# First stage of a transformer layer in groups of four row tiles, with features on partitions and the normalization's subtraction and scaling on GpSimd

**Profile.** The page is one execution under the profiler, slowest core; times in us unless marked ns, Lnnn a source line. Parts: engine busy times, 40 slices in busy tenths (PEclk is TensorE's granted clock), DMA queues, the critical chain, the costliest instruction groups (busy, mean ns, idle before and its releaser), DMA issues.

```text
span 665.5 us, 9076 instructions; the slowest of 8 cores (659.4 to 665.5 us)
## 1 busy us (share of the span) xinstructions
PE 543.2 (82%) x3024; PEld 273.8 (41%) x3024; DVE 391.1 (59%) x707; ACT 394.9 (59%) x604; POOL 37.6 (6%) x56
## 2 busy tenths in 40 slices
PE   0055666658299999999999999996899999999974
PEld 0044444445034444444444444443344444444432
DVE  0575555662736666666666666358275675675633
ACT  0067777775299999999999999912123223223211
POOL 8700000000510000000000000000000000000000
PEclk9998666775599999999999999997899999999978
DMA  8844343310399998000000000260030330110111
GB/s 178 132 126 134 121 127 128 128 63 2 52 152 169 170 168 116 0 1 1 1 0 1 1 0 24 104 191 0 1 124 4 128 121 6 64 64 1 64 64 64
DMA packets 14622, 49.81 MB, mean 75 GB/s; under 512 B 6576, under 2 KB 6576, under 8 KB 10608
## 3 DMA queue, kind: packets, MB, share of 16 engines
q0 software_dynamic: 9232, 15.67, 15.9%
q1 hardware_dynamic: 5344, 33.56, 14.7%
HBM read 56.50 MB, written 8.39 MB: 98 GB/s over the span
## 4 chain that ended last, share of the span: by engine, by line
PE 71%; DVE 9%; ACT 9%; issue 6%; DMA 3%; DVEq 0%; ACTq 0%; POOL 0%; POOLq 0%
PE psS L484 17%; PE psF L575 17%; PE psO L497 16%; PE psW L542 7%; DMA wqbaug_b<-wqbaug 3%; PE psC L378 3%; PE psP L363 2%; ACT lnb L650 2%; DVE st L801 2%; PE psPr L440 1%; PE psPr L453 1%; DVE slab L821 1%; PE psPr L474 1%; PE psF L588 1%; PE psF L585 1%
## 5 line engine op out<-in xcount | busy, mean ns | idle before, releaser
L710 ACT ACTIVATE eS<-psS 128x1024 bf16<-128x1024 f32 x256 | 244.5, 1028 | 19.2 <-PE psS L484 17.0
L484 PE MATMUL psS<-QX,cT 128*128 128x512 bf16 x512 | 153.8, 383 | 1.7 <-DVE QX L877 1.7
L497 PE MATMUL psO<-eS,V 128*65 128x512 bf16 x512 | 152.1, 379 | 0.6 <-ACT eS L710 0.6
L575 PE MATMUL psF<-Wt,lnT 128*128 128x512 bf16 x512 | 120.1, 391 | 3.9 <-DVE xr L1027 3.8
L363 PE MATMUL psP<-ident_b,lnb 128*128 128x128 bf16 x256 | 28.4, 272 | 82.1 <-ACT lnb L650 43.6
L497 PEld LDWEIGHTS psO<-eS,V 128*65 128x65 bf16 x512 | 56.9, 111 | 59.8 <-DVE O_s L885 3.9
L575 PEld LDWEIGHTS psF<-Wt,lnT 128*128 128x128 bf16 x512 | 50.6, 100 | 65.5 <-issue 11.2
L484 PEld LDWEIGHTS psS<-QX,cT 128*128 128x128 bf16 x512 | 41.6, 98 | 50.4 <-ACT eS L710 29.1
L363 PEld LDWEIGHTS psP<-ident_b,lnb 128*128 128x128 bf16 x256 | 20.5, 120 | 94.7 <-issue 94.6
L1010 DVE BATCH_NORM_STATS2 st6f<-psF 128x6 f32<-128x512 f32 x32 | 21.5, 693 | 58.0 <-PE psF L588 58.0
L542 PE MATMUL psW<-wo_b,woL 128*128 128x512 bf16 x224 | 50.0, 379 | 3.4 <-ACT a_sb L744 3.4
(11 more groups left out here) (119 smaller groups left out, 558.2 us busy)
## 6 DMA issues: line engine op xcount, KB each, us to landing
xtmp<-x_full SPq DMA_DIRECT2D x16, 1024.0 KB, 6.1
Wt<-wt POOLq DMA_DIRECT2D x16, 512.0 KB, 53.9
xr<-x_full SPq DMA_DIRECT2D x8, 1024.0 KB, 6.7
out<-xr SPq DMA_DIRECT2D x7, 1024.0 KB, 4.1
wo_b<-wo POOLq DMA_DIRECT2D x1, 4096.0 KB, 31.6
out<-xr SPq DMA_DIRECT2D x4, 256.0 KB, 2.5
wqkva_b<-wqkva POOLq DMA_DIRECT2D x1, 768.0 KB, 16.1
agw_b<-agw POOLq DMA_DIRECT2D x1, 544.0 KB, 77.1
```

What stands on the lines that cost most here:

```text
L484: mm = te.matmul(psS[g % 2][:, c * 512:(c + 1) * 512], cT[:, kt * 128:(kt + 1) * 128], QX[h % 2][:, c * 512:(c + 1) * 512], start=True, st ...
L497: mm = te.matmul(psO[i % 3][0:65, :], Vsb[kt][:, h * 65:(h + 1) * 65], eS[g % NE][:, c * 512:(c + 1) * 512], start=(kt == 0), stop=(kt == ...
L575: te.matmul(psF[:, c * 512:(c + 1) * 512], lnT2[q % 2][:, t * 128:(t + 1) * 128], Wt_sb[t][:, c * 512:(c + 1) * 512], start=(t == 0), stop ...
L710: ac.activation(eS[g % NE][:, :], psS[g % 2][:, :], AF.Exp, scale=SCALE).then_inc(a_exp, 1)._wait_ge(t_S, g + 1)
```

**Old kernel.**

| | before |
|---|---|
| time, median of 3 runs | 666.87 us (665.58 to 667.29) |
| profiled execution, time | 667.01 us |
| its span, slowest core | 665.5 us |
| span of the 8 cores | 659.4 to 665.5 us |
| granted TensorE clock, mean of a core | 0.916 to 0.923 |
| busy share PE, DVE, ACT, POOL | 82%, 59%, 59%, 6% |
| exponentials of attention (L710), x256 | 244.5 us, 1028 ns each |

**Task.**

```python
x = x + layernorm(attn(layernorm(x)))
x = x + layernorm(ffn(layernorm(x)))

def attn(h):                              # 16 heads
    q = rms_norm(h @ wq_a) @ wq_b         # 2048 -> 64 -> 16 * (64 + 64 rotary)
    ckv, k_pe = split(h @ wkv_a)          # 2048 -> 64 latent + 64 rotary, one for all heads
    k_nope, v = split(rms_norm(ckv) @ wkv_b)
    q_pe, k_pe = rope(q_pe), rope(k_pe)
    return softmax([q_nope, q_pe] @ [k_nope, k_pe].T / sqrt(128)) @ v @ wo

def ffn(h):                               # 2048 -> 2048, with 8 low-rank experts of rank 16
    return h @ W.T + b + top-2 of 8 gated (h @ A_e.T @ B_e.T)
```

**Modification.** Row tiles are handled in groups of four. GpSimd makes `(x - mean) * rstd` in one `tensor_scalar` for a tile; x has six buffers and the normalized tile three. All transposes of a tile go to two 1024-wide tiles in PSUM, which ScalarE alone evicts, in two pieces. For a group of 512 rows the weights are now the stationary operand, so that 256 output features lie on partitions, in two accumulations (latent and rotary keys; query latent and the same rotary keys in swapped order). The sums of squares are one float32 product with a matrix of two blocks of ones; the roots are taken 512 wide. VectorE applies the rotary embedding group by group. GpSimd's DMA issues are in another order, the scaling of the query weight comes at tile 4, the merged query-key weight at the end of the stage, the queries of head 0 before the last group's projection, and the values of the last four tiles within head 0. Most removed lines are left out below.

```diff
+GR = 4
+NXT = 6
...
         PS1 = contextlib.ExitStack()
-        psP = PS1.enter_context(nc.psum_tensor("psP", [128, 1024], F32))
-        psC = PS1.enter_context(nc.psum_tensor("psC", [128, 512], F32))
-        psQ = PS1.enter_context(nc.psum_tensor("psQ", [128, 512], F32))
-        psV = [PS1.enter_context(nc.psum_tensor(f"psV{i}", [128, 1024], F32)) for i in range(2)]
+        psP = [PS1.enter_context(nc.psum_tensor(f"psP{i}", [128, 1024], F32)) for i in range(2)]
+        psA = PS1.enter_context(nc.psum_tensor("psA", [128, 512], F32))
+        psB = PS1.enter_context(nc.psum_tensor("psB", [128, 512], F32))
+        psX = [PS1.enter_context(nc.psum_tensor(f"psX{i}", [128, 512], F32)) for i in range(2)]
...
-                if rt >= 3:
-                    sp.wait_ge(a_ln, rt - 2)
-                sp.dma_start(out=xtmp[rt % 3][:, :],
-                             in_=x_full[rt * 128:(rt + 1) * 128, :]).then_inc(d_x[rt % 3], 16)
+                if rt >= NXT:
+                    sp.wait_ge(x_ln, rt - NXT + 1)
+                sp.dma_start(out=xtmp[rt % NXT][:, :],
+                             in_=x_full[rt * 128:(rt + 1) * 128, :]).then_inc(d_x[rt % NXT], 16)
...
         @blk.gpsimd
         def _pool(pl):
+            pl.dma_start(out=ident_b[:, :], in_=ident_d[:, :]).then_inc(d_ident, 16)
+            pl.dma_start(out=wqkva_b[:, :].rearrange("p (t c) -> p t c", c=256),
+                         in_=wqkva_d.rearrange("(t p) c -> p t c", p=128)).then_inc(d_wqkva, 16)
+            pl.memset(eps_b[:, :], EPS_LN).then_inc(p_eps, 1)
+            pl.memset(eps_r[:, :], EPS_RMS).then_inc(p_eps, 1)
             pl.dma_start(out=cosk_b[:, :], in_=cosk_d[:, :]).then_inc(d_rope, 16)
             pl.dma_start(out=sink_b[:, :], in_=sink_d[:, :]).then_inc(d_rope, 16)
+            pl.dma_start(out=wkvbv_b[:, :], in_=wkvbv_d[:, :]).then_inc(d_wkvbv, 16)
             pl.dma_start(out=wqbaug_b[0:64, 0:NH * 192].rearrange("p (h c) -> p h c", c=192)[:, :, 64:192],
                          in_=wqbaug_d.rearrange("p (h c) -> p h c", c=128)).then_inc(d_wq, 16)
             pl.dma_start(out=wqnt_b[:, :], in_=wqnt_d[:, :]).then_inc(d_wqk, 16)
...
             for rt in range(RT_F):
+                pl.wait_ge(a_rstd, rt + 1)
+
+                if rt >= 3:
+                    pl.wait_ge(t_T, 2 * (rt - 2))
+                pl.tensor_scalar(lnb[rt % 3][:, :], xtmp[rt % NXT][:, :], mv[rt % 2][:, 0:1],
+                                 rstd[rt % 2][:, 0:1], ALU.subtract, op1=ALU.mult).then_inc(x_ln, 1)
+
+            pl.wait_ge(t_PB, RT_F // GR)
...
+                te.wait_ge(x_ln, rt + 1)
+                for half in range(2):
+
+                    if rt >= 1:
+                        te.wait_ge(a_slab, 2 * (rt - 1) + half + 1)
+                    for t in range(8):
+                        tt = half * 8 + t
+                        mm = te.matmul(psP[half][:, t * 128:(t + 1) * 128],
+                                       lnb[rt % 3][:, tt * 128:(tt + 1) * 128], ident_b[:, :],
                                        start=True, stop=True)
                     mm.then_inc(t_T, 1)
 
...
+            def project(g):
+                if g == 0:
+                    te.wait_ge(d_wqkva, 16)
+                te.wait_ge(a_slab, 2 * GR * (g + 1))
+                if g >= 1:
+                    te.wait_ge(a_sq, g)
+                    te.wait_ge(v_ct, g)
+                for ps, c, done in ((psA, 0, t_PA), (psB, 128, t_PB)):
+                    for t in range(RT_F):
+                        mm = te.matmul(ps[:, :], wqkva_b[:, t * 256 + c:t * 256 + c + 128],
+                                       slab[g % 2][:, t * 512:(t + 1) * 512], start=(t == 0),
                                        stop=(t == RT_F - 1), skip_group_check=True)
+                    mm.then_inc(done, 1)
...
+            def squares(g):
+                k = X_AT["R", g]
+                if g == 0:
+                    te.wait_ge(p_blk, 3)
+                te.wait_ge(a_sq, g + 1)
+                wait_x(k)
+                te.matmul(psX[k % 2][:, :], blk_f[:, :], sq[:, :], start=True,
+                          stop=True).then_inc(t_X, 1)
 
...
+                if rt >= 2 * GR and rt % GR == 0:
+                    values(rt - 2 * GR + 2)
+                    values(rt - 2 * GR + 3)
+                if rt >= GR and rt % GR == 0:
+                    project(rt // GR - 1)
+                if rt >= GR and rt % GR == 2:
+                    squares(rt // GR - 1)
+                if rt >= GR and rt % GR == 3:
+                    values(rt // GR * GR - GR)
+                    values(rt // GR * GR - GR + 1)
+            values(RT_F - GR - 2)
+            values(RT_F - GR - 1)
+            te.wait_ge(a_slab, 2 * RT_F)
+            merge_qk()
+            te.wait_ge(v_wq, 1)
+            te.wait_ge(v_wqk, 1)
+            te.wait_ge(p_one, 4)
+            te.wait_ge(v_ct, RT_O // GR)
+            for c in range(2):
+                te.matmul(psP[c][:, 0:512], wqbaug_b[:, 0:128], rqT[:, c * 512:(c + 1) * 512],
+                          start=True, stop=True).then_inc(t_Qa, 1)
+                te.matmul(psP[c][:, 512:1024], wqbaug_b[:, 128:256], rqT[:, c * 512:(c + 1) * 512],
+                          start=True, stop=True).then_inc(t_Qb, 1)
+            project(RT_F // GR - 1)
+            squares(RT_F // GR - 1)
...
+                if h == 0 and kt in (0, 2, 3, 5):
+                    values(RT_F - GR + (0, 2, 3, 5).index(kt))
+                if h == 0 and kt == 11:
+                    te.wait_ge(v_VL, 2 * GR)
                 if h + 1 < NH:
-                    if kt == 0:
+                    if kt == (0 if h else 8):
                         query_a(h + 1, 0)
-                    if kt == 2:
+                    if kt == (2 if h else 10):
                         query_b(h + 1, 0)
-                    if kt == 5:
+                    if kt == (5 if h else 11):
                         query_a(h + 1, 1)
-                    if kt == 7:
+                    if kt == (7 if h else 13):
...
+            def inv_std(rt):
                 i2 = rt % 2
                 ac.wait_ge(v_stat, rt + 1)
+                if rt >= 2:
+                    ac.wait_ge(x_ln, rt - 1)
                 ac.activation(rstd[i2][:, :], mv[i2][:, 1:2], AF.Ln,
                               bias=eps_b[:, 0:1]).then_inc(a_lnrs, 1)
                 ac.wait_ge(a_lnrs, rt + 1)
                 ac.activation(rstd[i2][:, :], rstd[i2][:, :], AF.Exp,
                               scale=-0.5).then_inc(a_rstd, 1)
+            def slab_out(rt):
+                for half in range(2):
+                    ac.wait_ge(t_T, 2 * rt + half + 1)
+                    if rt >= 2 * GR and half == 0:
+                        ac.wait_ge(t_PB, rt // GR - 1)
+                    ac.activation(
+                        slab[rt // GR % 2][:, :].rearrange("p (t r) -> p t r", r=512)[
+                            :, half * 8:(half + 1) * 8, rt % GR * 128:(rt % GR + 1) * 128],
+                        psP[half][:, :].rearrange("p (t r) -> p t r", r=128),
+                        AF.Identity).then_inc(a_slab, 1)
+            def square(g):
+                own = g < RT_O // GR
+                ac.wait_ge(t_PA, g + 1)
+                if g >= 1:
+                    ac.wait_ge(t_X, X_AT["R", g - 1] + 1)
+                mm = ac.activation(sq[0:64, :], psA[0:64, :], AF.Square)
+                if own:
+                    ac.wait_ge(t_PB, g + 1)
+                    mm = ac.activation(sq[64:128, :], psB[0:64, :], AF.Square)
+                mm.then_inc(a_sq, 1)
+            def inv_rms(g):
+                k = X_AT["R", g]
+                n = 128 if g < RT_O // GR else 64
+                ac.wait_ge(t_X, k + 1)
+                if g >= 1:
+                    ac.wait_ge(v_ct, g)
+                ac.activation(rs[0:n, :], psX[k % 2][0:n, :], AF.Ln, scale=1.0 / 64.0,
+                              bias=eps_r[0:n, 0:1]).then_inc(x_X, 1)
+                ac.wait_ge(x_X, k + 1)
+                ac.activation(rs[0:n, :], rs[0:n, :], AF.Exp, scale=-0.5).then_inc(a_rs, 1)
             def values_out(rt):
+                for half in range(2):
+                    k = X_AT["V", rt, half]
+                    ac.wait_ge(t_X, k + 1)
+                    ac.activation(
+                        Vsb[rt][:, half * 520:(half + 1) * 520].rearrange("p (h c) -> p h c", c=65)[:, :, 0:64],
+                        psX[k % 2][:, :].rearrange("p (h c) -> p h c", c=64),
+                        AF.Identity).then_inc(x_X, 1)
             ac.wait_ge(p_eps, 2)
+            inv_std(0)
             for rt in range(RT_F):
                 if rt + 1 < RT_F:
+                    inv_std(rt + 1)
+                if rt >= GR and rt % GR == 1:
+                    square(rt // GR - 1)
+                slab_out(rt)
+                if rt >= 2 * GR and rt % GR == 0:
+                    values_out(rt - 2 * GR + 2)
+                    values_out(rt - 2 * GR + 3)
```

(166 more changed lines are left out.)

135 lines of the change are left out of this document (4 added, 131 removed).

**Predicted.** The stage before attention was taken as a ring of hand-overs, bound by no single engine. First scores at 126 to 129 instead of 182.8 us save 55 us, less 3 us in head 0: 52 us, giving 615 us, range 598 to 637.

**Outcome.** The kernel now needs 0.72% less time.

The changed kernel takes 661.67 us (median) against 666.38 us before: a ratio of 0.9928 with a 95% interval of 0.9908 to 0.9947. It is faster, by 5 us and not by 52 us. One of its four runs took 692.8 us, with the cores of one die at a lower granted clock (0.868 to 0.893 instead of 0.93), and is left out of the ratio.

A forecast was written before the change was run, and what follows sets the result against it.

The forecast's parts named there:

- the price of the GpSimd pass: Stage before attention: GpSimd's added pass was estimated at 4 us a tile, bounded below by a same-width memset of 1.83 us.
- the sum: Stage before attention: 18 us, three tiles to 30, three groups of 25 us to 105, tail; first scores at 126 to 129.
- The fourth tile normalized: Start of the stage: first normalized tile at 18 us, then three tiles at 4 us each, to 30 us.
- The other twelve: Rest of the stage: three groups of 25 us (11 of projection, 14 for three tiles not beside it), to 105 us.
- The tail from there to the first scores: End of the stage: merged weights and queries 5 us, last projection 11, squares, root and latents 5.
- Evictions of 1024 columns: ScalarE, per tile: two 1024-wide evictions at 1.02 us and one such for values, within 4.5 us of work.
- the projection of a group: TensorE, 32 products of 512 columns: up to 13.7 us, about 7 at full clock, while transposes stand still.
- the earlier start: Start of the stage: statistics come before the weight wait, some 12 us earlier; first normalized tile at 18 us.
- The 3 us expected to be lost in head 0: Attention, head 0: the values moved into it cost about 3 us, leaving 52 us of the 55 us gain.
- The rival: Stage before attention: a 10 us GpSimd pass alone paces it, 200 us, time 685 us; chance of slower 0.04.

**Why the prediction was wrong.**

The prediction was 615 us (598 to 637), with first scores at 126 to 129 us; the kernel takes 661.7 us, and on the profiled core the scores begin at 173.3 us. Its direction was right, its size eleven times too large (52 us instead of 4.7 us).

**The step that failed: the price of the GpSimd pass.** It was taken as 4 us, an estimate from nothing but a memset of the same width of 1.83 us, which is only a lower bound. It measured 7.24 us, in all sixteen passes of the profiled core. At 4 us a group of four tiles asks GpSimd for 16 us, which fits within the 25 us that the sum had for a group (projection 11 us, 14 us for the three tiles that don't fall beside it), so GpSimd was not seen as the pace. At 7.24 us it asks for 29 us, and it is the pace. That is the main cause of the measured outcome: from 16.6 to 149.0 us the stage is GpSimd's sixteen passes, 115.7 us, and 16.6 us of holes between them. With statistics and roots made three tiles ahead, so that only the holes went, the passes took 116.1 us in one piece and the kernel 645.1 us; with the pass on VectorE, where it takes 1.34 us, the kernel took 648.9 us; with it back on ScalarE 656.7 us. In the old, ungrouped stage the same pass on GpSimd took the kernel to 718.6 us.

**The holes.** The prediction put nothing down for an engine that waits in its own order. GpSimd runs dry four times, 16.6 us in all. The third and fourth hole (4.9 and 5.1 us) come at the second and third projection: VectorE's rotary embedding waits for the projection's end, and the next tile's statistics, which need nothing of it, stand behind it in the program. The first (4.7 us) is not the projection's: the statistics stand behind the scaling of the query weight, which waits for a transfer until 54.2 us and then takes 6.4 us instead of 0.75 us. On the one core where it was through at 53.2 us this hole is missing. The second (1.9 us) comes behind the first projection, with a slow addition of VectorE in front of it. The removal of all four was worth 16.5 us.

**The terms, against the changed kernel's trace.** The fourth tile normalized: 30 us forecast, 45.6 us measured (16.64 + 4 x 7.24). The other twelve: 75 us forecast, 103.4 us measured (149.0 - 45.6), of which 86.9 us are passes and 16.6 us holes. The tail from there to the first scores: 21 to 24 us forecast, 24.3 us measured. So 16 us and 28 us, the two terms in which the pass stands, are 44 of the 44 to 47 us by which the first scores are late.

**What a right price would not have mended.** The pass is what binds in the changed kernel, but a second limit lies close beneath it. With the pass on VectorE and statistics ahead the kernel took 641.1 us and scores began at 154.4 us, only 4 us and 2 us better than with GpSimd's passes in one piece. So price and holes together are worth 20.6 us of the 46.7 us by which the time was missed. The step from one projection to the next is then 25 to 30 us, where the sum had 25 us, but the first projection ended at 67.5 us where the sum had 41 us. Of these 26.5 us 13.6 are a wait for its weight: TensorE was free at 44.5 us and the transfer ended at 58 us. The rest lies before that: the fourth tile's evictions ended at 43.4 us, where the sum began the projection at 30 us. The projection itself took 9.5 us where the sum had 11 us. The weight is now issued before all the other weights but is a third larger (1 MB), with six x tiles of 1 MB issued beside it; in the changed kernel that transfer takes 41.5 us, before the change 16.1 us. That the x tiles are what holds it up is argued from this and was not tried. The prediction had looked at transfers only for the wait that the change removes, VectorE's for the query weight at the start. That wait has moved and not gone: in this kernel VectorE stands 16.8 us for the same weight at tile 4, until 61.7 us. In the changed kernel the projection's weight costs nothing, because GpSimd is later still.

**What was right.** Evictions of 1024 columns at 1.02 us; the projection of a group, forecast at 7 to 13.7 us, took 8.1 to 8.5 us; the earlier start (first statistics at 11.7 us instead of 29.8 us, first pass at 16.6 us instead of 35.0 us) and the short tail of 24.3 us, which are what the kernel gains. The 3 us expected to be lost in head 0 are about what a comparison of the cores shows: from first to last scores they took 249.5 to 250.8 us before and 252.6 to 254.2 us after. A kernel without those values gets 2 us of this back (250.9 us), though it was no faster in total, 661.4 us.

**The rival had the mechanism.** The way named for the kernel to get slower was a GpSimd pass of 10 us that alone paces the stage. The mechanism is the one that came, at 7.24 us. The rival's own sum with that price, 18 + 16 x 7.24 + 22 = 156 us, is what the kernel without the holes measured (first scores at 156.4 us), and the 17 us from there to the changed kernel's 173.3 us are the holes. That it agrees so well is in part luck: there the first pass began at 16.3 us and not at 18 us, and the tail took 24.0 us and not 22 us.

**What to carry to other kernels.**

An operation moved to an engine whose price for it isn't in the trace is the first thing to bound from above, not only from below: ask at what price it becomes the pace (here 25 / 4 = 6.3 us by the forecast's own 25 us for a group of four) and at what price it eats the gain in first scores (here (182.8 - 16.6 - 24) / 16 = 8.9 us, or 7.9 us with the 16.6 us of holes taken off), and make the forecast hang on that. It cost 7.24 us. Wherever a stage works in groups, look at each engine's program for work that needs nothing of the group's big step, or of a late transfer, but stands behind something that does. A transfer that was in time before has to be looked at again when its size and its company change.

**What the runs showed of the hardware.**

**GpSimd's subtraction and scaling.** 128x2048, float32 in and bf16 out with two scalars from columns, took 7228 to 7242 ns in all of the passes of the changed kernel's profiled core, 3.5 ns for each of 2048 columns; VectorE's for the same form 1277 to 1340 ns, ScalarE's Identity with scale and bias 2093 ns. The Trainium skill, page GPSIMD Engine Reference, section 4.1 Engine selection, has one-input elementwise work on GpSimd as roughly at line rate and two-input work as about twice as slow as VectorE's. By these traces it is 5.4 times VectorE's time, and the measurement decides.

**VectorE beside GpSimd.** The scaling of the query weight (64x2048 bf16, SBUF to SBUF) took 6364 ns beside GpSimd's pass and 745 ns where GpSimd was idle. The lines are those of the changed kernel and of the kernel with the pass on VectorE:

```profile
L887 DVE TENSOR_SCALAR wqbaug_b<-wqbaug_b,qnw_b x1: 6364/6364/6364, 54.2 to 54.2; 64x2048 bf16<-64x2048 bf16 x1
```

```profile
L887 DVE TENSOR_SCALAR wqbaug_b<-wqbaug_b,qnw_b x1: 745/745/745, 56.8 to 56.8; 64x2048 bf16<-64x2048 bf16 x1
```

In the changed kernel it ends at 60.6 us, half a microsecond after the GpSimd pass that was running when it began (52.8 to 60.0 us). That is so on every core: it begins 0.5 to 5.7 us into a pass and ends 0.54 to 0.55 us after that pass, on all eight cores of the changed kernel and of the one with statistics three tiles ahead, so it takes from 2.07 to 7.32 us. The addition that closes the rotary embedding (`cT<-u_s,t_s`, two float32 inputs in SBUF) took 4954 ns once, beside a pass, and 685 ns otherwise, with GpSimd idle. It is held for less than the whole pass. Whenever it began in the first 5 us of a pass of 7.24 us, it ended 5.2 us after the pass began, 2 us before its end: on core 0 of the changed kernel it began 4.4 us into the pass and took 0.78 us, and with statistics three tiles ahead it took 1.78 to 4.64 us by the same rule in the second and third group. What in the pass ends at that point isn't shown. The statistics, with one float32 input, took 0.67 us either way. The Trainium skill, page GPSIMD Engine Reference, section 1. Specifications, says that GpSimd shares its SBUF interfaces with VectorE, with contention for VectorE's instructions in a two-port mode or with two SBUF inputs; the second case is what this trace has in the addition, and the first would fit the scaling; that the two are held for different lengths the page doesn't say. Before the change that scaling took 6.58 us just as GpSimd was filling the value tiles with ones, and it ended at 29.9 us, GpSimd's filling at 29.4 us.
